# ScalarE takes the row norm of both closing LayerNorms of the first layer, and the vector sums and one TensorE block change places

## The chip, the cores and the metric

The program runs on one core of a Trainium2 chip. The time is that of the device for one execution, in microseconds (us). A second number, the span, is the stretch that the hardware profiler saw between the first and the last instruction of one profiled execution. The engines are called TensorE (PE in the profile, PEld for its weight loads), VectorE (DVE), ScalarE (ACT), GpSimd (POOL) and SyncE (SP).

## The reference

Two layers work on `x`, 4 batches of 1024 rows of 128 numbers. Each is an attention part and a feed-forward part, and each part is added back through a closing LayerNorm. The change touches only the first layer, the "front":

```python
x = x + _layernorm(_L0_attn_ref(_layernorm(x), guidance))       # "trajectories"
x = x + _layernorm(_L0_ffn_ref(_layernorm(x), W1, b1, W2, b2))  # a two-layer FFN, relu between
x = x + _layernorm(_L1_attn_ref(_layernorm(x), ...))            # 16-head attention
x = x + _layernorm(_L1_ffn_ref(_layernorm(x), ...))             # mixture of 8 experts

def _layernorm(x, eps=1e-05):
    m, v = mean(x), var(x)                                      # over the 128 numbers of a row
    return (x - m) / sqrt(v + eps)
```

`_L0_attn_ref` takes differences of neighbouring rows, weighs them by a softmax over 64 guidance vectors ("influence"), blends the two, and sums a window of the last 8 with position weights, divided by the sum of the weights.

## The kernel before, in words

A batch is 8 tiles of 128 rows, rows on the partitions. Each engine has a program written out by hand, and semaphores join them; nothing reorders instructions at run time, so an engine that waits holds up all that stands behind it in its program.

The front is one loop over `b` from 0 to 4, run by TensorE, VectorE and ScalarE alike. Round `b` does the trajectories of batch `b` and the FFN of batch `b - 1` (`ffn` in the code), mixed on each engine. So round 0 holds trajectories alone, rounds 1 to 3 hold both, and round 4 holds the FFN of batch 3 alone. Then the second layer's attention begins (`attention_pe` and its like), which reads `xt_hi` and `xt_lo`, the normed and turned rows of the last task.

What each engine does in a round that holds both:

- **TensorE**: `differences(b)`, the transposes of the FFN's input (`x_transposed(ffn, 1)`), `products(b)`, `hidden(ffn, 0)`, `transposes(b)`, `hidden(ffn, 1)`, `outs(ffn, 0)`, `influence(b)`, `outs(ffn, 1)`, `window(b)`, and `x_transposed(ffn, 2)`, which turns the rows that the FFN has just finished, for the second layer. `differences(b)` waits until the PSUM tile `sc1`, which holds the window sums of the round before, has been read (`fr_freed`).
- **VectorE**: the statistics of the FFN's input (`ffn_rows(ffn, 1)`), the low parts of the turned rows (`lo_part`), the statistics of the next batch (`unit_rows`), `lengths(b)`, the split of the hidden activations into a high and a low half (`split_hidden`, lines 1984 and 1986), `blend_weights(b)`, `blended(b)` (line 1929, needs influence), `ffn_out` (line 1993 takes both halves of the FFN's output from PSUM into `psums`; then statistics, row norm and sum into `x`), `ffn_rows(ffn, 2)`, and `trajectories(b)` (statistics of the window sums, row norm into `yt`, sum into `x`).
- **ScalarE**: `difference_rows(b)`, the row norm of the FFN's input (`rows`, line 443), `hi_part`, `exponentials(b)`, `relu`, the row norm of the next batch, `rows(ffn, ..., 2)` and `hi_part(ffn, 2)`.

Statistics of 8 tiles are the instructions BATCH_NORM_STATS2 (line 401, or 1941 for the window sums) and BATCH_NORM_AGGREGATE, and then some ten small ones that make 1/sqrt of the variance. A row norm from factors (`ln_rows`, line 443) is 8 activations, `x * scale + bias`, with a scale and a bias for each row; `ln_factors` makes these (`fac`) on VectorE. The two closing LayerNorms before the change do without: VectorE subtracts the mean and multiplies in 8 instructions (line 450 for the FFN, in `ln_add`; line 1958 for the trajectories).

Of the kernel before, what the change touches and what calls it, by code (L numbers as in the profile page):

```python
# [18 lines left out]
ALU = mybir.AluOpType  # L19
# [3 lines left out]
P = 128  # L23
B, S, C = 4, 1024, 128
# [141 lines left out]
def mixed_stack(nc, emb, guid, f_w1, f_b1, f_w2, f_b2, wq, wk, wv, wproj, qw, kw, omega, u_in,  # L166
                m_w1, m_b1, m_w2, m_b2, gate_w, sh_w, sh_b, gamma, beta, out, k):
    with ExitStack() as ctx:
# [12 lines left out]
        def count(name, per, first=0):  # L181
            return Count(sem(name), per, first)
# [204 lines left out]
        fr_out = count("fr_ffn_done", 2)  # L387
        fr_d = sem("fr_dve_step")
        fr_freed = count("fr_window_sums_read", 1)

        TB = NT * C

# [1263 lines left out]
        def _(pe):  # L1656
# [106 lines left out]
            for b in range(B + 1):  # L1763
                ffn = b - 1
                if b < B:
                    differences(b)
                if b:
                    x_transposed(ffn, 1)
                if b < B:
                    products(b)  # L1770
                if b:
                    pe.wait_ge(s_split, SPLITS * n_front)
                    pe.wait_ge(fr_hi.sem, fr_hi.at(ffn, 1))
                    pe.wait_ge(fr_lo.sem, fr_lo.at(ffn, 1))
                    hidden(ffn, 0)
                if b < B:
                    transposes(b)
                if b:
                    hidden(ffn, 1)
                    outs(ffn, 0)  # L1780
                if b < B:
                    influence(b)
                if b:
                    outs(ffn, 1)
                if b < B:
                    window(b)
                if b:
                    x_transposed(ffn, 2)
# [5 lines left out]
        def _(act):  # L1794
# [42 lines left out]
            for b in range(B + 1):  # L1837
                ffn = b - 1
                if b < B:
                    difference_rows(b)  # L1840
                if b:
                    rows(ffn, fr_rows, 1, fr_fac, xf, 1)
                    hi_part(ffn, 1)
                if b < B:
                    exponentials(b)
                if b:
                    relu(ffn, range(8))
                if b + 1 < B:
                    act.wait_ge(fr_diff.sem, fr_diff.at(b, 2))
                    rows(b + 1, tr_rows, 1, tr_fac, xn, 0)  # L1850
                if b:
                    rows(ffn, fr_rows, 2, fr_fac, xf, 2)
                    hi_part(ffn, 2)
# [5 lines left out]
        def _(dve):  # L1859
# [72 lines left out]

            def trajectories(b, st):
                _, xb = batch_of(b)
                dve.wait_ge(fr_traj.sem, fr_traj.at(b, 1))
                dve.tensor_scalar(wsum, wk_bank[0][:, 0:NT], 1e-8, None, ALU.max).then_inc(st.sem, st.one())
                dve.wait_ge(st.sem, st.now())
                dve.reciprocal(wsum, wsum).then_inc(st.sem, st.one())
                dve.wait_ge(st.sem, st.now())
                for t in range(NT):  # L1940
                    dve.bn_stats(bst[:, t, :], sc[1][:, t * P:(t + 1) * P]).then_inc(st.sem, st.one())
                dve.wait_ge(st.sem, st.now())
                for t in range(NT):
                    dve.bn_aggr(mv[:, t, :], bst[:, t, :]).then_inc(st.sem, st.one())
                dve.wait_ge(st.sem, st.now())

                dve.tensor_tensor(ve[:, 0:NT], mv[:, :, 1], wsum, ALU.mult).then_inc(st.sem, st.one())
                dve.wait_ge(st.sem, st.now())
                dve.tensor_tensor(ve[:, 0:NT], ve[:, 0:NT], wsum, ALU.mult).then_inc(st.sem, st.one())
                dve.wait_ge(st.sem, st.now())  # L1950
                dve.tensor_scalar(ve[:, 0:NT], ve[:, 0:NT], LN_EPS, None, ALU.add).then_inc(st.sem, st.one())
                dve.wait_ge(st.sem, st.now())
                rsqrt(dve, st, NT)
                dve.tensor_tensor(rst[:, 0:NT], rst[:, 0:NT], wsum, ALU.mult).then_inc(st.sem, st.one())
                dve.wait_ge(st.sem, st.now())
                rows = tiles(rows_b[:, :])
                for t in range(NT):
                    last = dve.tensor_scalar(rows[:, t, :], sc[1][:, t * P:(t + 1) * P], mv[:, t, 0:1], rst[:, t:t + 1],
                                             ALU.subtract, ALU.mult)
                last.then_inc(fr_freed.sem, 1)  # L1960
                dve.wait_ge(fr_freed.sem, fr_freed.at(b, 1))
                dve.tensor_tensor(xb, xb, rows_b[:, :], ALU.add).then_inc(st.sem, st.one())
                dve.wait_ge(st.sem, st.now())
# [25 lines left out]
            def ffn_out(b, st):  # L1989
# [5 lines left out]
                                             fb2[:, :].unsqueeze(1).broadcast_to([P, NJ, C]), ALU.mult, ALU.add).then_inc(st.sem, st.one())  # L1995
                dve.wait_ge(st.sem, st.now())
                ln_stats(dve, st, lambda t: rows_f[:, t, :])
                rsqrt(dve, st, NT)
                ln_add(dve, st, rows_f, xb)


            st = Steps(Count(fr_d, 0), 0)
# [1 line left out]
            for b in range(B + 1):  # L2004
# [19 lines left out]
                    blended(b)  # L2024
                if b:
                    ffn_out(ffn, st)
                    ffn_rows(ffn, st, 2)
                if b < B:
                    trajectories(b, st)
            lo_part(B - 1, 2)  # L2030
            attention_dve(dve)
            moe_dve(dve)
# [31 lines left out]
```

## Time and profile before

| what | value |
|---|---|
| median of 3 runs | 1632.0 us (1630.25 to 1634.88) |
| the profiled execution's own time | 1631.72 us |
| its span | 1629.7 us |
| mean granted clock of TensorE | 0.912 of full speed |
| TensorE matmul busy | 1299.3 us, 80% of the span |
| VectorE busy | 1242.1 us, 76% |
| ScalarE busy | 890.6 us, 55% |
| GpSimd busy | 230.6 us, 14% |

The shares are means over the whole program. The front is its first sixth, and there no engine is busy all the time: the three of them wait for one another in turn, so the chain of waits tells more there than the busy shares.

### The profile page before, as it was taken

How to read it: one execution, taken by the hardware profiler on the slowest of the kernel's cores; microseconds unless marked ns; L12 is line 12 of the kernel's file. 1: busy time of each engine (PE TensorE's matmuls, PEld its weight loads, DVE VectorE, ACT ScalarE, POOL GpSimd, SP SyncE). 2: the span in 40 equal slices, each digit the busy share in tenths (PEclk: the TensorE clock that was granted, in tenths of full speed). 3: DMA queues.
4: the chain of work that ended last, by engine and by line, in shares of the span. 5: the costliest groups of instructions: out<-in, count | busy, mean ns of one | idle time of the engine just before them, and what ended most of it. 6: DMA issues, size and time to landing. Idle time of an engine off the chain costs nothing.

```text
span 1629.7 us, 36183 instructions
## 1 busy us (share of the span) xinstructions
PE 1299.3 (80%) x11615; PEld 688.1 (42%) x11615; DVE 1242.1 (76%) x3074; ACT 890.6 (55%) x1478; POOL 230.6 (14%) x250
## 2 busy tenths in 40 slices
PE   3365554379999999999999999999999339889880
PEld 2243332334343443434434343343434237777760
DVE  4778776578888888888888888888888776345555
ACT  3045233456666666666666666666666336546651
POOL 4400000000000000000000000000000054634403
PEclk9587786689999999999999999999999669999995
DMA  6400000123121121211212112121221134532111
GB/s 182 163 1 1 1 1 1 27 35 61 27 56 37 29 57 33 52 34 38 55 27 60 33 34 52 33 53 33 43 50 27 26 88 94 120 95 60 58 40 52
DMA packets 213659, 80.06 MB, mean 49 GB/s; under 512 B 181810, under 2 KB 208452, under 8 KB 212948
## 3 DMA queue, kind: packets, MB, share of 16 engines
q1 hardware_dynamic: 197332, 64.69, 18.3%
q0 software_dynamic: 4096, 8.40, 1.7%
q10 hardware_dynamic: 12160, 6.03, 1.2%
q8 instruction: 43, 0.70, 0.2%
q14 instruction: 28, 0.23, 0.0%
HBM read 16.92 MB, written 18.35 MB: 22 GB/s over the span
## 4 chain that ended last, share of the span: by engine, by line
PE 62%; DVE 15%; ACT 12%; issue 8%; POOL 1%; DMA 1%; ACTq 0%; SPq 0%; POOLq 0%; DVEq 0%
PE sc L601 14%; PE av L632 14%; PE wk L568 4%; PE wk L608 4%; ACT probs L750 3%; PE sc L1127 3%; ACT psums L715 2%; PE av L1146 2%; PE wk L539 2%; PE av L1144 2%; PE sc L1130 2%; PE wk L541 1%; PE wk L540 1%; DVE psums L860 1%; ACT psums L717 1%
## 5 line engine op out<-in xcount | busy, mean ns | idle before, releaser
L632 PE MATMUL av<-probs,v_rows 128*64 128x512 f32 (+3 forms) x1536 | 330.8, 509 | 26.0 <-ACT probs L750 26.0
L750 ACT ACTIVATE probs<-sc 128x1024 f32<-128x1024 f32 (+3 forms) x384 | 305.8, 805 | 47.2 <-PE sc L601 42.1
L601 PE MATMUL sc<-opq,opk 64*128 64x512 f16 (+3 forms) x2310 | 255.9, 327 | 12.0 <-ACT v_rows L686 11.2
L880 DVE TENSOR_TENSOR psums<-psums,probs 128x1024 f32<-128x1024 f32 (+3 forms) x256 | 219.2, 856 | 12.1 <-DVE rst L430 6.7
L601 PEld LDWEIGHTS sc<-opq,opk 64*128 64x128 f16 x2310 | 79.0, 94 | 271.2 <-issue 160.6
L1430 DVE TENSOR_TENSOR mo_hidden_lo<-mo_hidden,mo_hidden_hi 128x512 f16<-128x512 f32 x92 | 63.5, 690 | 113.7 <-ACT mo_hidden_hi L1236 113.5
L632 PEld LDWEIGHTS av<-probs,v_rows 128*64 128x64 f32 x1536 | 78.8, 135 | 123.4 <-issue 62.8
L601 PE MATMUL sc<-ramp_s,opb 64*128 64x512 f16 (+3 forms) x770 | 126.1, 324 | 0.0
L680 ACT ACTIVATE raw<-wk 128x512 f32<-128x512 f32 x136 | 80.6, 593 | 51.3 <-PE wk L541 49.3
L1008 POOL COPY wps<-wp 128x128 f32 x32 | 9.3, 292 | 688.1 <-PE wk L568 427.5
L715 ACT ACTIVATE psums<-wk 128x512 f32<-128x512 f32 x65 | 38.8, 598 | 123.6 <-PE wk L608 123.6
L1127 PE MATMUL sc<-mo_sorted,mo_w_h 128*128 128x128 f16 x368 | 86.3, 235 | 21.3 <-issue 10.0
L1232 ACT ACTIVATE mo_hidden<-sc 128x512 f32<-128x512 f32 x92 | 54.6, 593 | 88.5 <-PE sc L1130 86.0
L686 ACT ACTIVATE v_rows<-wk 128x512 f32<-128x512 f32 x66 | 39.3, 598 | 106.5 <-PE wk L552 106.5
L539 PE MATMUL wk<-wqkv_h,xt_hi 128*128 (+1 forms) x272 | 76.6, 282 | 19.3 <-ACT raw L680 11.5
L1130 PE MATMUL sc<-mo_onehot,mo_bias 128*128 x368 | 84.2, 229 | 0.2
L887 DVE TENSOR_TENSOR y<-y,wk 128x512 f32 (+1 forms) x66 | 45.0, 682 | 51.4 <-PE wk L568 51.4
L1128 PE MATMUL sc<-mo_sorted,mo_w_h 128*128 128x128 f16 x368 | 83.8, 228 | 0.0
L1129 PE MATMUL sc<-mo_sorted,mo_w_l 128*128 128x128 f16 x368 | 83.6, 227 | 0.0
L1144 PE MATMUL av<-mo_w_h,mo_hidden_hi 128*128 x368 | 79.2, 217 | 3.5 <-DVE mo_hidden_lo L1430 3.3
L1012 POOL TENSOR_SCALAR stage<-stage 128x512 f32<-128x512 f32 x16 | 23.8, 1490 | 410.5 <-DMA stage<-in_L_ffn_W 410.5
L800 DVE TENSOR_REDUCE ve<-qkn 128x32 f32<-128x2048 f32 x34 | 77.5, 2278 | 5.6 <-ACT qkn L695 5.6
(307 smaller groups left out, 3185.8 us busy)
## 6 DMA issues: line engine op xcount, KB each, us to landing
sorted_rows<-y SPq DMA_DIRECT2D x4, 1472.0 KB, 9.7
expert_rows<-mo_out_rows ACTq DMA_DIRECT2D x20, 256.0 KB, 2.3
stage<-in_L_ffn_W SPq DMA_DIRECT2D x18, 256.0 KB, 2.9
x<-in_L_attn_embeddings SPq DMA_DIRECT2D x4, 512.0 KB, 6.9
out<-x SPq DMA_DIRECT2D x3, 512.0 KB, 3.3
ramp_s<-const_ramp SPq DMA_DIRECT2D x1, 1152.0 KB, 5.9
opq<-rows SPq DMA_TRANSPOSE x66, 3.2
opk<-rows SPq DMA_TRANSPOSE x66, 3.2
```

Of the source, the lines that this page charges most:

```text
L539: pe.matmul(d, xt_hi[:, tok], wqkv[0][:, cols], start=t == 0, stop=False, skip_group_check=True)
L601: last = pe.matmul(sc[s % 2][:, e * 512:e * 512 + cols], left[half, :], right[half, :], start=n_part == 0, stop=n_part == len(passes) - 1, ...
L632: last = pe.matmul(av[c][e * D:(e + 1) * D, off:HALF], v_rows[u][:, kt, e * D:(e + 1) * D], probs[s % NPROBS][:, e, 0:HALF - off], start=k ...
L680: act.activation(raw[:, 2 * i:2 * i + 2, :, :].rearrange("p t h d -> p (t h d)"), wk_bank[w][:, :], ACT.Copy, scale=1 / WS).then_inc(at_fr ...
L750: act.activation(probs[s % NPROBS][:, :, 0:w], sc[s % 2][:, :].rearrange("p (e q) -> p e q", e=2)[:, :, 0:w], ACT.Exp).then_inc(at_exp.sem, 1)
L800: dve.tensor_reduce(ve[:, :], qkn[0][:, :, :, :].rearrange("p t h d -> p (t h) d"), AX, ALU.add).then_inc(st.sem, st.one())
L880: dve.tensor_tensor(total[:, :, off:HALF], base[:, :, off:HALF], p[:, :, 0:HALF - off], ALU.add).then_inc(at_sum.sem, 1)
L1127: pe.matmul(o, w1m[0][:, cols], xg[b % 2][:, 0, slots], start=j == 0, stop=False, skip_group_check=True)
L1128: pe.matmul(o, w1m[0][:, cols], xg[b % 2][:, 1, slots], start=False, stop=False, skip_group_check=True)
L1129: pe.matmul(o, w1m[1][:, cols], xg[b % 2][:, 0, slots], start=False, stop=False, skip_group_check=True)
L1130: last = pe.matmul(o, bhl[:, j * P:(j + 1) * P], onehot[:, bass.ds(e * P, P)], start=False, stop=True, skip_group_check=True)
L1144: pe.matmul(o, h_hi16[n % 4][:, part], w2m[0][:, cols], start=i % 4 == 0 and j == 0, stop=False, skip_group_check=True)
```

## The change

The `ln_add` of the FFN and the last lines of `trajectories` no longer norm rows on VectorE. VectorE makes factors into two more slots of `fac`, and ScalarE norms the rows with `ln_rows`: those of the FFN in place (`psums`), those of the trajectories from the PSUM tile `sc1` into `yt`. VectorE's sum into `x` waits for ScalarE. To leave something between factors and sum, the sums become functions of their own: the FFN's sum stands behind the statistics of the trajectories, and the trajectories' sum behind the statistics of the FFN's new rows. On TensorE, `influence(b)` goes ahead of `outs(ffn, 0)`.

```diff
@@ TensorE
                 if b:
                     hidden(ffn, 1)
-                    outs(ffn, 0)
                 if b < B:
                     influence(b)
                 if b:
+                    outs(ffn, 0)
                     outs(ffn, 1)
@@ ScalarE
                 if b:
+                    act.wait_ge(fr_out_fac.sem, fr_out_fac.at(ffn, 1))
+                    ln_rows(act, lambda t: rows_f[:, t, :], lambda t: rows_f[:, t, :], 4, fr_out_rows)
+                if b < B:
+                    act.wait_ge(fr_sum_fac.sem, fr_sum_fac.at(b, 1))
+                    ln_rows(act, lambda t: sc[1][:, t * P:(t + 1) * P], lambda t: tiles(rows_b[:, :])[:, t, :], 3, fr_freed)
+                if b:
                     rows(ffn, fr_rows, 2, fr_fac, xf, 2)
@@ VectorE, trajectories
-                dve.tensor_tensor(rst[:, 0:NT], rst[:, 0:NT], wsum, ALU.mult).then_inc(st.sem, st.one())
-                dve.wait_ge(st.sem, st.now())
-                rows = tiles(rows_b[:, :])
-                for t in range(NT):
-                    last = dve.tensor_scalar(rows[:, t, :], sc[1][:, t * P:(t + 1) * P], mv[:, t, 0:1], rst[:, t:t + 1],
-                                             ALU.subtract, ALU.mult)
-                last.then_inc(fr_freed.sem, 1)
+                dve.tensor_tensor(fac[:, 3, 0, :], rst[:, 0:NT], wsum, ALU.mult).then_inc(st.sem, st.one())
+                dve.wait_ge(st.sem, st.now())
+                dve.scalar_tensor_tensor(fac[:, 3, 1, :], mv[:, :, 0], -1.0, fac[:, 3, 0, :], ALU.mult,
+                                         ALU.mult).then_inc(fr_sum_fac.sem, 1)
+
+            def trajectories_added(b, st):
+                _, xb = batch_of(b)
                 dve.wait_ge(fr_freed.sem, fr_freed.at(b, 1))
                 dve.tensor_tensor(xb, xb, rows_b[:, :], ALU.add).then_inc(st.sem, st.one())
@@ VectorE, ffn_out
-                rsqrt(dve, st, NT)
-                ln_add(dve, st, rows_f, xb)
+                ln_factors(dve, st, 4, fr_out_fac)
+
+            def ffn_added(b, st):
+                _, xb = batch_of(b)
+                dve.wait_ge(fr_out_rows.sem, fr_out_rows.at(b, 1))
+                dve.tensor_tensor(xb, xb, rows_f.rearrange("p t c -> p (t c)"), ALU.add).then_inc(st.sem, st.one())
+                dve.wait_ge(st.sem, st.now())
@@ VectorE, the loop
                 if b:
                     ffn_out(ffn, st)
+                if b < B:
+                    trajectories(b, st)
+                if b:
+                    ffn_added(ffn, st)
                     ffn_rows(ffn, st, 2)
                 if b < B:
-                    trajectories(b, st)
+                    trajectories_added(b, st)
```

Line numbers of the changed kernel are 3 higher up to the loop of TensorE, and 9 to 18 higher behind ScalarE's. Three places show what stands where now.

TensorE in round 1, before the change, around influence (`sc<-g,probs`); `opq` and `opk` hold the first and the second half of the hidden activations, so the rows around it are the end of `outs(0, 0)` and the start of `outs(0, 1)`:

```order
L1755 MATMUL av<-fw_h,opq 128x128
L1757 MATMUL av<-fw_h,opq 128x128
L1758 MATMUL av<-fw_l,opq 128x128
L1705 MATMUL sc<-g,probs 128x128 x8
L1755 MATMUL av<-fw_h,opk 128x128
```

The same engine and round after the change; the three rows ahead of influence are the end of `hidden(0, 1)`, the two behind it the start of `outs(0, 0)`:

```order
L1747 MATMUL av<-xt_hi,fw_h 128x512
L1748 MATMUL av<-xt_lo,fw_h 128x512
L1749 MATMUL av<-xt_hi,fw_l 128x512
L1708 MATMUL sc<-g,probs 128x128 x8
L1758 MATMUL av<-fw_h,opq 128x128
L1760 MATMUL av<-fw_h,opq 128x128
```

Influence has moved ahead of 48 matmuls; both halves of `outs` now follow each other.

VectorE in round 1, before, from the end of the FFN's 1/sqrt to the first instructions of `trajectories` (the ten small ones of `ffn_rows` left out between are those of any statistics):

```order
L430 SCALAR_TENSOR_TENSOR rst<-nta,rst 128x8
L450 TENSOR_SCALAR psums<-psums,mv,rst 128x128 x8
L453 TENSOR_TENSOR x<-x,psums 128x1024
L401 BN_STATS bst<-x 128x6 x8
L405 BN_AGGR mv<-bst 128x2 x8
L407 TENSOR_SCALAR ve<-mv 128x8
```

The same place after the change: the factors of the FFN (lines 433 and 440) and at once the statistics of the trajectories,

```order
L433 SCALAR_TENSOR_TENSOR fac<-nta,rst 128x8
L440 SCALAR_TENSOR_TENSOR fac<-mv,fac 128x8
L1945 TENSOR_SCALAR sml<-wk 128x8
L1947 RECIPROCAL sml<-sml 128x8
L1950 BN_STATS bst<-sc 128x6 x8
L1953 BN_AGGR mv<-bst 128x2 x8
```

and behind these, the trajectories' factors, the FFN's sum and the statistics of the new rows:

```order
L1963 TENSOR_TENSOR fac<-rst,sml 128x8
L1965 SCALAR_TENSOR_TENSOR fac<-mv,fac 128x8
L2012 TENSOR_TENSOR x<-x,psums 128x1024
L404 BN_STATS bst<-x 128x6 x8
L408 BN_AGGR mv<-bst 128x2 x8
```

The two blocks of 8 row instructions are gone, and the sum of the FFN has the whole of `trajectories` ahead of it.

ScalarE between the last activation of `relu` in round 1 and `hi_part(0, 2)` (`xt_hi`), before:

```order
L1807 ACTIVATE probs<-av,fb 128x512 x2
L1812 ACTIVATE opk<-probs 128x512
L443 ACTIVATE v_rows<-x,fac 128x128 x16
L1799 ACTIVATE xt_hi<-wk 128x512 x2
L1822 ACTIVATE raw<-sc 128x1024
```

and after:

```order
L1815 ACTIVATE opk<-probs 128x512
L446 ACTIVATE v_rows<-x,fac 128x128 x8
L446 ACTIVATE psums<-psums,fac 128x128 x8
L446 ACTIVATE yt<-sc,fac 128x128 x8
L446 ACTIVATE v_rows<-x,fac 128x128 x8
L1802 ACTIVATE xt_hi<-wk 128x512 x2
```

The 16 activations of before were two groups of 8, for the next batch and for the FFN's new rows; the two added groups stand between them. Over the whole front ScalarE gets 64 such activations more (8 groups of 8), and VectorE has 64 row instructions fewer.

## Rows read from the trace of the kernel before

**Rows 1.** The page, first line.
```profile
span 1629.7 us, 36183 instructions
```
**Rows 2.** Stretches of the span: length, busy time (instructions) by engine, granted clock, DMA.
```profile
297.70:1629.70 1332.00, 1160.06 (x10702) 590.80 (x10702) 1036.61 (x2222) 788.69 (x1180) 194.72 (x209) 0.95 0.23 49
```
**Rows 3.** The chain that ended last, in round 2: start, length, what.
```profile
165.88 2.16 DVE qkn L1929 x8
168.65 0.70 DVE psums L1993
...
187.00 2.65 DVE yt L1958 x8
...
189.78 1.94 PE wk L1734 x8
```
**Rows 4.** VectorE in order of time, round 2: start, length, instruction [idle before <-releaser].
```profile
160.70 1.49 DVE L1986 TENSOR_TENSOR opk<-probs,opk 128x512 f16<-128x512 f32 x2
...
169.53 1.64 DVE L401 BATCH_NORM_STATS2 bst<-psums 128x6 f32<-128x128 f32 x8 [0.19 <-DVE psums L1993]
...
175.99 1.22 DVE L453 TENSOR_TENSOR x<-x,psums 128x1024 f32<-128x1024 f32 x1
177.40 1.65 DVE L401 BATCH_NORM_STATS2 bst<-x 128x6 f32<-128x128 f32 x8 [0.18 <-DVE x L453]
...
181.67 0.17 DVE L437 SCALAR_TENSOR_TENSOR fac<-mv,fac 128x8 f32<-128x8 f32 x1
181.76 0.16 DVE L1936 TENSOR_SCALAR sml<-wk 128x8 f32<-128x8 f32 x1
```
**Rows 5.** TensorE in order of time, round 2: first matmul of outs, then influence.
```profile
160.26 0.23 PE L1755 MATMUL av<-fw_h,opq 128*128 128x128 f16 x1 [3.16 <-ACT probs L1807]
...
164.67 1.16 PE L1705 MATMUL sc<-g,probs 64*128 64x128 f32 x16
```
**Rows 6.** Stretches of TensorE alone: length, busy (matmuls), granted clock, DMA.
```profile
59.13:66.27 7.14, 7.13 (x16) 0.56 1.01 426
88.10:101.96 13.86, 12.97 (x45) 0.59 0.00 0
104.58:107.37 2.79, 2.79 (x49) 1.00 0.02 6
108.46:111.15 2.69, 2.69 (x50) 1.00 0.00 0
111.15:115.17 4.02, 4.02 (x19) 1.00 0.00 0
146.16:157.10 10.94, 8.49 (x46) 1.00 0.00 1
157.10:160.26 3.16, 0.00 (x1) 1.00 0.00 0
161.00:164.30 3.30, 3.30 (x34) 0.50 0.00 0
```
**Rows 7.** In order of time, end of round 0: VectorE's row norm, then TensorE's differences.
```profile
71.55 2.64 DVE L1958 TENSOR_SCALAR yt<-sc,mv,rst 128x128 f32<-128x128 f32 x8
...
74.33 0.77 PE L1668 MATMUL sc<-v_rows,tables_s 128*128 128x128 f32 x2 [8.07 <-DVE yt L1958]
```
**Rows 8.** In order of time, rounds 2 to 4: ScalarE, VectorE and TensorE where rounds join.
```profile
181.96 3.18 ACT L443 ACTIVATE v_rows<-x,fac 128x128 f32<-128x128 f32 x8 [17.42 <-DVE fac L437]
191.85 1.09 ACT L1799 ACTIVATE xt_hi<-wk 128x512 f16<-128x512 f32 x2 [6.71 <-PE wk L1734]
...
227.15 1.65 DVE L401 BATCH_NORM_STATS2 bst<-psums 128x6 f32<-128x128 f32 x8 [0.19 <-DVE psums L1993]
...
253.26 3.18 ACT L443 ACTIVATE v_rows<-x,fac 128x128 f32<-128x128 f32 x8 [2.71 <-DVE fac L437]
...
256.50 1.97 PE L1734 MATMUL av<-ident_s,v_rows 128*128 128x128 f32 x8 [7.16 <-ACT v_rows L443]
```
**Rows 9.** Line 443 alone: count, shortest/median/longest in ns, first and last start, shapes.
```profile
L443 ACT ACTIVATE v_rows<-x,fac x96: 477/479/550, 17.0 to 292.5; 128x128 f32<-128x128 f32 x96
```

More of the change, by code:

```diff
@@ L389, in mixed_stack @@
         fr_freed = count("fr_window_sums_read", 1)
+        fr_sum_fac = count("fr_window_factors_ready", 1)
+        fr_out_fac = count("fr_ffn_factors_ready", 1)
+        fr_out_rows = count("fr_ffn_rows_normed", 1)
         TB = NT * C
```

## Prediction

> **What bounds the kernel now.** I read the stretches first. From 297.7 us on, the second layer runs for 1332 us at a granted clock of 0.95 [rows 2]; the change leaves it alone, so only the front, the first 298 us, can gain or lose, and whatever it does is handed on one for one: the chain of waits runs unbroken through its end.
>
> Next I read that chain in round 2 [rows 3]. The reader should see that from 165.88 to 189.6 us it is VectorE and nothing else: blend, the FFN's output, statistics, row norm, sum, statistics, again statistics, row norm (line 1958). Then it passes to TensorE, whose transposes (189.78) had waited for that last row norm, and whose differences of the next round stand behind them. ScalarE is idle there, but for one row norm of 3.18 us [rows 8].
>
> Last I read what is ahead of 165.88. VectorE had finished the hidden halves at 160.70 + 1.49 = 162.19 [rows 4] and waited 3.7 us for influence, which TensorE began at 164.67, because `outs(1, 0)` (160.26 on) stood ahead of it [rows 5]. TensorE itself had been idle for 3.16 us ahead of `outs` [rows 6].
>
> Call S the start of the FFN's statistics (169.53 in round 2 [rows 4]). I cost each round in two pieces: when S comes, and what lies between S and the next round.
>
> **From S to the next round, rounds 1 and 2.** Before: S to TensorE's transposes is 189.78 - 169.53 = 20.25 us. After, from rows of round 2:
> - Statistics and rsqrt, to the next instruction: 181.76 - 177.40 = 4.36 [rows 4]; the factors are out 0.08 later.
> - Trajectory statistics to the factors: line 1958 starts at 187.00 [rows 3], where now one small instruction of 0.17 stands, with the next starting 0.08 after its start: 187.08 - 181.76 = 5.32. VectorE is at S + 9.68.
> - The FFN's rows on ScalarE: factors at S + 4.44, 0.12 of handover (181.67 + 0.17 to 181.96 [rows 4, 8]), 3.18 for 8 rows and 0.06 to the next engine (253.26 to 256.50 is 3.24 [rows 8]): S + 7.80. That is 1.9 us ahead of the sum, so it costs nothing. Uncovered it costs 7.80 - 6.46 = 1.34 us, where 6.46 is 175.99 - 169.53 [rows 4].
> - Sum to next statistics 177.40 - 175.99 = 1.41, then 4.44 to the factors, then 0.12 and 3.24 to TensorE: 9.68 + 1.41 + 4.44 + 3.36 = 18.89.
> - The trajectories' rows leave ScalarE at about S + 13.1, ahead of VectorE's later sum (S + 15.45) and of TensorE. Their source is PSUM, which no ScalarE row of this shape shows; I take the 3.18 us of line 443, and 2.3 us of cover allow 0.29 us more per row, on a median of 479 ns [rows 9].
>
> So S to the transposes falls from 20.25 to 18.89: **1.36 us** in rounds 1 and 2. The chain has moved from the trajectories' row norm to the FFN's new rows.
>
> **When S comes, rounds 1 to 3.** Influence now runs in the hole ahead of `outs`; the blend starts at 162.2 and is off the chain, which goes through `outs` twice. The price of `outs` depends on TensorE's clock. In round 1 both halves ran at full clock, 2.79 and 2.69 us; in round 2 the clock fell to 0.50 from 161.0 to 164.3, and the first half took 164.67 - 160.26 = 4.41 us [rows 5, 6]. In round 1, S gains just influence's slot, 108.46 - 107.37 = **1.09**. In round 2 at full clock the halves end at 160.26 + 2.79 + 2.69 = 165.74; 0.2 later VectorE takes the second half, and 169.53 - 168.65 = 0.88 after that [rows 3, 4] comes S = 166.82: **2.71** gained. With the low clock as now it is 1.09. The fall came after 3.16 us without a matmul; influence fills 1.1 of these. I take full clock, and keep both ends. Round 3 repeats round 2.
>
> **From S of round 3 to round 4.** Before: 253.26 - 227.15 = 26.11 us to the row norm of the FFN's input [rows 8]. After: the trajectories' sum starts at S + 15.45, its factors are out at S + 21.3, but ScalarE first has `hi_part(2, 2)` in its program: 191.85 - 189.78 = 2.07 after the transposes and 1.09 long [rows 3, 8], so until S + 18.89 + 3.16 = S + 22.05. Gain **4.1**.
>
> **What it costs.** In round 0 nothing covers ScalarE: the rows were done at 71.55 + 2.64, and differences began at 74.33 [rows 7]; now 71.55 + 0.17 + 0.12 + 3.24 = 75.08, **0.75** lost. In round 4 there are no trajectories to cover the FFN's rows: **1.34** lost.
>
> A rule speaks against the move. The Trainium skill, "ScalarE: Activation LUTs", section "Rules for kernel authors", says to leave adding and multiplying to VectorE rather than ScalarE. The trace agrees as to the price by itself: 8 rows take ScalarE 3.18 us, and VectorE 2.64 even from PSUM; by the rule alone every norm that moves is a loss, as in the third rival below.
>
> **Sum.** -0.75 + (1.09 + 1.36) + (2.71 + 1.36) + (2.71 + 4.1) - 1.34 = 11.24 us. The profiled execution took 1631.72 us for a span of 1629.7 [rows 1], 0.3 under the median of 1632.0, so I forecast 1631.72 - 11.24 = **1620.5 us**, faster. Below 1627, or above 1637, a time differs from before by over 0.3% (4.9 us), about what a measurement of this kernel can tell from no change.
>
> **The rivals.**
> - *The clock falls in `outs` as it does now.* Rounds 2 and 3 gain 1.09 each: the sum is 8.0, 1623.7 us (one round only: 1622.1). For it: rounds 2 and 3 both show the fall. Against: the shorter hole.
> - *The clock is low in products and hidden too, in round 2 or 3.* Round 1 shows it: from products to the end of hidden 13.86 us at a mean clock of 0.59, against 10.94 at 1.00 [rows 6]. Each such round costs 2.9: 1623.4 or 1626.3. If round 1 should lose its low stretch instead, 1617.6.
> - *Nothing covers ScalarE* (the rule's case): all eight norms cost, 4 x 1.34 + 4 x 0.75 = 8.4, against 1.09 + 2 x 2.71 = 6.5 from TensorE's order: 1633.6. It takes rows that need over S + 9.68 - 4.44 - 0.18, 5.06 us for eight in place of 3.18. Line 443's longest of 96 is 550 ns [rows 9].
> - *Influence's move buys nothing*, since something else holds up `outs` or the blend: -0.75 + 1.36 x 2 + 4.1 - 1.34 = 4.7, 1627.0. Against: `outs` waits for ScalarE's relu at 160.26 [rows 5], which does not depend on influence.
> - *Slower: TensorE's clock stays low through rounds 1 to 3*, because its work is more bunched. Then products and hidden cost 2.9 in two rounds more, `outs` 4.41 - 2.79 = 1.62 for each of six halves, and the window 7.14 in place of 4.02 [rows 6], of which about 1.4 is slack ahead of the trajectories' statistics: 5.8 + 9.7 + 3 x 1.7 = 20.6, so 1641.1. It decides when over half of that, 11.2, comes true. Against: the stretches at 1.00 (104.58 to 115.17, 146.16 to 157.10) are those where TensorE's work is dense, and the change takes idle time away.
>
> In the same skill, "TensorE: Matmul & The Clock Gate", Part 1, it is said that where a kernel's fast clock sets in shifts between its own executions. One profile here cannot show that; if so, it speaks for a range that takes in the first two rivals.
>
> **How the numbers follow.** Forecast 0.44; fall in `outs` in one or both rounds 0.28; low products and hidden 0.09, round 1 losing its low stretch 0.05; nothing covers ScalarE 0.04; influence buys nothing 0.06; slower 0.04. Faster are the first four, 0.86, and 0.01 of the case at the edge (influence, 1627.0); same is the rest of that case and the one without cover, 0.09; slower 0.04. For 8 in 10 I go from 1616.5, a little under the round 1 case, to 1626.5, just over the second rival.
>
> **What would show it.** In the profile after: VectorE's FFN sum (line 2012) should start without a wait, 9.7 us after S, and its trajectory sum (line 1971) too; in round 4 line 2012 should wait some 3.3 us for ScalarE. The blend should start right behind the last hidden half, and the window behind the second `outs`. Transposes (line 1737) should come 18.9 us after S, released by ScalarE's rows. A granted clock under 1.00 between `outs` and the window decides between forecast and first rival. It would be wrong if VectorE waits at line 2012 in rounds 1 to 3, or if the stretch behind the front, 1332 us now, grows.

## Result and the profile after

The changed kernel takes 1623.1 us (median of 5 runs, 1620.2 to 1624.4) against 1633.6 (median of 5 runs beside them, 1630.3 to 1636.3): a ratio of 0.9933, 95% interval 0.9914 to 0.9951, or 10.5 us faster. The forecast was 1620.5 in a range of 1616.5 to 1626.5. The profiled execution took 1623.1 us.

The page's first line, which answers to [rows 1], and the stretch behind the front, which answers to [rows 2]:

```profile
span 1621.3 us, 36191 instructions
```

```profile
285.51:1621.30 1335.79, 1162.79 (x10702) 592.79 (x10702) 1037.13 (x2222) 788.90 (x1180) 195.60 (x209) 0.94 0.24 49
```

The second layer starts at 285.51 us in place of 297.70, so the front has gained 12.19 us. But the stretch behind it, which the change leaves alone, took 1335.8 us in place of 1332.0, at a granted clock of 0.94 in place of 0.95; so the span shows 8.4.

VectorE in round 2, in order of time (start, length, instruction, idle before and its releaser), which answers to [rows 4]:

```profile
157.56 2.15 DVE L1938 SCALAR_TENSOR_TENSOR qkn<-sc,sml,raw 128x128 f32<-128x128 f32 x8
160.23 0.69 DVE L2002 SCALAR_TENSOR_TENSOR psums<-av,fb 128x512 f32<-128x512 f32 x1 [0.52 <-PE av L1761]
162.91 0.69 DVE L2002 SCALAR_TENSOR_TENSOR psums<-av,fb 128x512 f32<-128x512 f32 x1 [1.99 <-PE av L1761]
163.79 1.65 DVE L404 BATCH_NORM_STATS2 bst<-psums 128x6 f32<-128x128 f32 x8 [0.19 <-DVE psums L2002]
...
168.08 0.17 DVE L440 SCALAR_TENSOR_TENSOR fac<-mv,fac 128x8 f32<-128x8 f32 x1
...
173.40 0.17 DVE L1965 SCALAR_TENSOR_TENSOR fac<-mv,fac 128x8 f32<-128x8 f32 x1
173.48 1.22 DVE L2012 TENSOR_TENSOR x<-x,psums 128x1024 f32<-128x1024 f32 x1
174.88 1.65 DVE L404 BATCH_NORM_STATS2 bst<-x 128x6 f32<-128x128 f32 x8 [0.18 <-DVE x L2012]
...
179.16 0.17 DVE L440 SCALAR_TENSOR_TENSOR fac<-mv,fac 128x8 f32<-128x8 f32 x1
179.25 1.22 DVE L1971 TENSOR_TENSOR x<-x,yt 128x1024 f32<-128x1024 f32 x1
```

S, the start of the FFN's statistics, is now 163.79. From there to 179.25 VectorE waits for no other engine: the FFN's sum (line 2012) starts at S + 9.69 and the trajectories' sum (line 1971) at S + 15.46, both without idle time ahead of them. Ahead of S it waits for the two halves of `outs` (0.52 and 1.99 us), and no longer for influence: the blend (157.56, line 1938; line 1929 before the change) starts without idle time ahead of it, where it had waited 3.69 us before.

ScalarE in the same order, rounds 0 and 2 to 4, which answers to the rows of line 443 (now 446) in [rows 8]:

```profile
71.36 2.90 ACT L446 ACTIVATE yt<-sc,fac 128x128 f32<-128x128 f32 x8 [30.83 <-DVE fac L1965]
...
168.28 3.18 ACT L446 ACTIVATE psums<-psums,fac 128x128 f32<-128x128 f32 x8 [8.29 <-DVE fac L440]
173.60 2.90 ACT L446 ACTIVATE yt<-sc,fac 128x128 f32<-128x128 f32 x8 [2.14 <-DVE fac L1965]
179.45 3.18 ACT L446 ACTIVATE v_rows<-x,fac 128x128 f32<-128x128 f32 x8 [2.94 <-DVE fac L440]
...
240.56 3.18 ACT L446 ACTIVATE v_rows<-x,fac 128x128 f32<-128x128 f32 x8
```

In round 2 the moved rows (168.28 and 173.60) end at 171.46 and 176.50, two and almost three us ahead of VectorE's sums. Eight rows whose source is PSUM take 2.90 us, not 3.18. The `v_rows` group at 179.45 is what TensorE waits for next:

```profile
74.41 0.77 PE L1671 MATMUL sc<-v_rows,tables_s 128*128 128x128 f32 x2 [8.53 <-ACT yt L446]
...
152.48 1.16 PE L1708 MATMUL sc<-g,probs 64*128 64x128 f32 x16
155.71 0.23 PE L1758 MATMUL av<-fw_h,opq 128*128 128x128 f16 x1 [2.07 <-ACT probs L1810]
...
162.71 0.44 PE L1718 MATMUL sc<-qkn,tables_s 128*128 128x128 f32 x2
...
182.69 1.97 PE L1737 MATMUL wk<-ident_s,v_rows 128*128 128x128 f32 x8 [15.96 <-ACT v_rows L446]
```

These TensorE rows of the changed kernel answer to those in [rows 3, 5, 7]. Transposes come at 182.69, which is S + 18.90 (before, S + 20.25), released by ScalarE. Influence runs in the hole ahead of `outs`, and the window (162.71) stands right behind the second half. The hole is 2.07 us in place of 3.16, yet the clock still falls. TensorE's stretches (length, busy and matmuls, granted clock, DMA) for products to hidden and the first half of `outs` in round 1, and for the two halves in round 2, which answer to [rows 6]:

```profile
86.75:97.70 10.95, 8.51 (x48) 1.00 0.00 0
100.86:105.12 4.26, 4.26 (x48) 0.61 0.02 4
...
155.71:160.03 4.32, 4.32 (x49) 0.60 0.01 4
160.03:162.71 2.68, 2.68 (x52) 1.00 0.00 0
```

In round 2 the first half of `outs` takes 4.32 us at 0.60, as before (4.41), against 2.79 at full clock. In round 1 the low stretch has changed places: products and hidden are now at 1.00 (10.95 us in place of 13.86 at 0.59), and the first half of `outs`, at full clock before, takes 4.26.

Piece by piece, from the marks of the two traces (us gained; T is the start of the transposes of the new rows):

| piece | forecast | measured |
|---|---|---|
| round 0, start of the differences (74.33, now 74.41) | -0.75 | -0.08 |
| round 1, differences to S (37.90, now 34.52) | 1.09 | 3.38 |
| rounds 1 and 2, S to T (20.25, now 18.90) | 1.36 each | 1.35 each |
| round 2, T to S (37.05, now 35.96) | 2.71 | 1.09 |
| round 3, T to S (37.37, now 35.91) | 2.71 | 1.46 |
| S of round 3 to S of round 4 (50.25, now 45.35) | 4.1 | 4.90 |
| round 4, S to T (15.66, now 16.92) | -1.34 | -1.26 |
| front | 11.24 | 12.19 |
| behind the front | 0 | -3.8 |

### The profile page after: what moved, and what is told of

It is laid out like the page before. It is cut to its first block, busy times and chain, and to the rows that moved or that the text cites. A ratio compares the mean times of both kernels' runs of the same rounds, so it can differ in the third digit from the quotient of the medians.

```text
span 1621.3 us, 36191 instructions
## 1 busy us (share of the span) xinstructions
PE 1294.9 (80%) x11615; PEld 687.2 (42%) x11615; DVE 1225.6 (76%) x3018; ACT 915.0 (56%) x1542; POOL 231.5 (14%) x250
## 3 DMA queue, kind: packets, MB, share of 16 engines
HBM read 16.92 MB, written 18.35 MB: 22 GB/s over the span
## 4 chain that ended last, share of the span: by engine, by line
PE 61%; DVE 14%; ACT 13%; issue 9%; POOL 1%; DMA 1%; ACTq 0%; SPq 0%; DVEq 0%; POOLq 0%
PE sc L604 14%; PE av L635 13%; PE wk L571 4%; PE wk L611 4%; ACT probs L753 3%; PE sc L1130 3%; ACT psums L718 2%; PE av L1149 2%; PE wk L542 2%; ACT v_rows L446 2%; PE av L1147 2%; PE sc L1133 2%; ACT psums L720 1%; PE wk L543 1%; PE wk L544 1%
## 5 line engine op out<-in xcount | busy, mean ns | idle before, releaser
L1130 PE MATMUL sc<-mo_sorted,mo_w_h 128*128 128x128 f16 x368 | 86.4, 235 | 21.3 <-issue 10.5
```

The lines of the kernel that those rows point to most:

```text
L1130: pe.matmul(o, w1m[0][:, cols], xg[b % 2][:, 0, slots], start=j == 0, stop=False, skip_group_check=True)
```

## Experiments

The differences are against the changed kernel where nothing else is said. "Second layer" is the first matmul behind the front (297.70 before, 285.51 after).

**1 and 2: one part alone.** `e1_order_only` is the kernel before with only TensorE's new order:

```diff
                     hidden(ffn, 1)
-                    outs(ffn, 0)
                 if b < B:
                     influence(b)
                 if b:
+                    outs(ffn, 0)
                     outs(ffn, 1)
```

`e2_scalar_only` is the changed kernel with these lines put back, so that TensorE has its old order and only VectorE's and ScalarE's part of the change is left.

> The kernel before, with only influence ahead of both halves of outs; VectorE still norms the rows. Theory (two separate gains; the chain ahead of S goes through outs): the FFN's statistics start about 1.1 us earlier in each of rounds 1 to 3, up to 3.4 in a round whose products and hidden come back to full clock; from S to the transposes nothing changes (20.25 us). The second layer begins at 292 to 294.5 us in place of 297.7, and the kernel is 3.3 to 6 us faster than before. Rival (VectorE is the bound of the front, and order on TensorE is worth nothing while it still norms the rows): the second layer begins at 297 to 298, time as before.

> The changed kernel with the old order on TensorE (half of outs, influence, half of outs). Theory: S to the transposes stays 18.9 us in rounds 1 and 2, and S of round 3 to the next row norm 22.0; S itself comes as late as before. The second layer begins at 289 to 291.5 us (285.5 after the whole change, 297.7 before), 6 to 8.5 us faster than before. Rival (the gain is TensorE's order): 295 or later, at most 3 us faster.

Measured: order alone 1626.6 us (1624.7 to 1634.8), ratio 0.9966 (0.9946 to 0.9986); ScalarE's part alone 1630.3 (1628.3 to 1635.8), ratio 0.9981 (0.9967 to 0.9995). By the ratios that is 5.6 and 3.1 us, 8.7 together against 10.9 for both; the intervals are wide, since the times of each kernel differ by 7 to 10 us from run to run, and the first one's mean clock lies between 0.901 and 0.913. S to T settles which part does what: 20.28 with the order alone, 18.91 with ScalarE alone (round 1). What lies between T and S does not repeat: in these two profiles it takes 37.90 and 39.20 us in round 2, where the kernel before took 37.05. TensorE's mean clock there is 0.75 in both, against 0.89 before. The second kernel's round 2:

```profile
131.74:170.94 39.20, 32.67 (x217) 0.75 0.00 1
```

So both expectations missed at the second layer, which begins at 295.62 and 297.50 us, later than said; the gain of ScalarE's part alone is also smaller than said, about what its rival gave. How much of the whole gain is TensorE's order, and how much needs both parts, stays open.

**3 and 4: the cover taken away, and the engine changed back.** `e3_sums_at_once` leaves the norms on ScalarE but puts the FFN's sum right behind its own statistics:

```diff
                     ffn_out(ffn, st)
-                if b < B:
-                    trajectories(b, st)
-                if b:
                     ffn_added(ffn, st)
                     ffn_rows(ffn, st, 2)
                 if b < B:
+                    trajectories(b, st)
                     trajectories_added(b, st)
```

On ScalarE the new rows (`rows(ffn, fr_rows, 2, ...)`) go ahead of the trajectories' to match. `e4_vector_norms` keeps both new orders, but VectorE norms the rows from the factors, ahead of each sum. Here are the FFN's lines; the trajectories' are alike, and ScalarE's two groups are gone:

```diff
+                dve.wait_ge(fr_out_fac.sem, fr_out_fac.at(b, 1))
+                ln_rows_dve(lambda t: rows_f[:, t, :], lambda t: rows_f[:, t, :], 4, fr_out_rows)
                 dve.wait_ge(fr_out_rows.sem, fr_out_rows.at(b, 1))
```

> The changed kernel, but each sum on VectorE stands right behind the statistics of its own task, as in the kernel before, so that nothing covers ScalarE (ScalarE norms the FFN's new rows ahead of the trajectories' then). Theory (ScalarE's rows are only free under other work of VectorE): VectorE waits 3.3 us at the FFN's sum and some 3 us at the trajectories' sum in rounds 1 to 3; S to the transposes 22.0 us in place of 18.9, S of round 3 to the next row norm 28 in place of 22.0; the second layer begins at 297 to 299 us, and the time is that of before within 2 us. Rival (4.8 us of VectorE's work less in each round is the gain, wherever the sums stand): begins by 289 us, at least 7 us faster than before.

> The changed kernel, but VectorE norms the rows itself, from the same factors, right ahead of each sum; the order of the sums and TensorE's order stay. Theory: the order of sums alone gains nothing without ScalarE: S to the transposes is 18.9 + 2.2 = 21.1 us (20.25 before the change), S of round 3 to the next row norm 26.1 as before; rounds 0 and 4 get back 0.5 and 1.3 us. The second layer begins at 291.5 to 293 us, 4.5 to 6 us faster than before, all from TensorE's order. Rival (the sums' order is the gain and ScalarE adds nothing): begins at 284 to 287 us.

Measured: 1636.8 us (1632.5 to 1638.7), ratio 1.0018 (1.0007 to 1.0028), second layer at 297.53; and 1633.1 (1630.3 to 1634.6), ratio 0.9992 (0.9981 to 1.0002), second layer at 294.95. The first is 2.9 us slower than before by its ratio, a little more than the 2 us said; the second, from which 4.5 to 6 us were expected, cannot be told from the kernel before. VectorE in round 2 of the first (factors, then the sum) and of the second (the row norms, then the sum):

```profile
170.73 0.17 DVE L440 SCALAR_TENSOR_TENSOR fac<-mv,fac 128x8 f32<-128x8 f32 x1
174.15 1.23 DVE L2012 TENSOR_TENSOR x<-x,psums 128x1024 f32<-128x1024 f32 x1 [3.25 <-ACT psums L446]
```

```profile
176.78 2.13 DVE L2007 TENSOR_SCALAR psums<-psums,fac 128x128 f32<-128x128 f32 x8
178.94 1.23 DVE L2016 TENSOR_TENSOR x<-x,psums 128x1024 f32<-128x1024 f32 x1
```

Without cover VectorE stands for 3.25 us at the sum: S to T is 21.98 in round 1 and 21.96 in round 2, 3.08 and 3.06 above the changed kernel, and S of round 3 to S of round 4 is 51.44 in place of 45.35. These three (3.08, 3.06, 6.1) are the 12.0 us by which the second layer comes later, but for 0.2. So the same instructions on the same engines gain or lose by where the sums stand. With the norms on VectorE and the order kept, S to T is 21.08 and 21.42 us, more than the 20.25 before the change, and S of round 3 to S of round 4 is 50.18, as before: the new order of the sums gains nothing there without ScalarE. The second layer comes at 294.95, later than expected, because T to S was 38.1 in round 2 of that profile, 2.1 more than in the changed kernel, at a clock of 0.74 in place of 0.89.

This weighs the rule named in the prediction (the Trainium skill, "ScalarE: Activation LUTs", section "Rules for kernel authors", adding and multiplying to VectorE): here the kernel that follows it takes 1633.1 us and the one that breaks it 1623.1, since VectorE is the chain between S and T. Where nothing covers ScalarE the trace agrees with it, as the third experiment and the eighth show.

**5 to 7: the clock.** Does TensorE's clock stay up when its idle stretches are filled? Matmuls whose results nothing reads fill these holes. `e5_fill_outs` fills the hole ahead of `outs`, `e6_fill_long` the long one ahead of the transposes, `e7_fill_all` these two and the one ahead of the transposes of the next input (`x_transposed(ffn, 1)`):

```diff
+            def warm(o, n):
+                for _ in range(n):
+                    pe.matmul(o, fw1[0][:, 0:P], fw1[0][:, 0:HID], start=True, stop=True)
...
+                    if b > 1:
+                        warm(av[0][:, :], 10 if b < B else 16)
                     x_transposed(ffn, 1)
...
                     influence(b)
+                    if b:
+                        warm(sc[1][:, 0:512], 9)
...
+                    warm(sc[0][:, 0:512], 64 if b < B else 72)
                     x_transposed(ffn, 2)
```

> The changed kernel with 9 matmuls of 512 columns (constants, into a PSUM tile that is free there, results unused) on TensorE between influence and the first half of outs in rounds 1 to 3; they fill the 2.06 us in which TensorE waits for ScalarE's relu. Theory (the fall of the clock in outs comes from the idle hole ahead of it, so the 2.71 us that were forecast for rounds 2 and 3 are there to be had): the first half of outs takes 2.8 us in place of 4.3, S comes 1.5 us earlier in each of three rounds, the second layer begins at 281 us in place of 285.5, some 4.5 us faster than the changed kernel. Rival (the clock falls for what came earlier, the thin stretch of hidden): the first half of outs stays at 4 us or more, time of the changed kernel within 1 us.

> The changed kernel with 64 such matmuls (72 in round 4) in the long hole between the window (in round 4: outs) and the transposes of the FFN's new rows, 16 us in which TensorE has nothing to do. Theory (idleness is what lowers the clock): transposes take 1.1 us in place of 1.97, differences run at full clock and save some 1.4 us more, in rounds 2 and 3; round 4's hidden and the head of the second layer save 1 to 2 us each: 6 to 9 us faster than the changed kernel, and the times of the runs lie closer together. Rival (the matmuls stand in the way: with the clock low they last twice as long and hold up the transposes): transposes come later than 19.5 us after S, slower than the changed kernel by 3 us or more.

> The two fillings together, and 10 such matmuls (16 in round 4) ahead of the transposes of the FFN's input in rounds 2 to 4. Theory: the clock stays at 1.00 from round 2 on; 9 to 14 us faster than the changed kernel (about 1610 to 1614 us), and the runs spread over 3 us or less, since what differs from run to run is TensorE's clock in the front. Rival (the spread and the level come from the second layer): not more than 3 us faster, spread as before, 4 to 10 us.

Measured: 1620.4 us (1619.0 to 1621.8), ratio 0.9914 (0.9892 to 0.9936); 1623.8 (1622.2 to 1625.6), 0.9942 (0.9920 to 0.9963); 1610.6 (1610.0 to 1614.7), 0.9865 (0.9841 to 0.9889). TensorE's stretches in the first, transposes to `outs` and `outs` to S; in the second, T to S and ten us of its products and hidden; in the third, T to S in rounds 2 and 3:

```profile
130.15:157.00 26.85, 23.11 (x110) 0.75 0.00 1
157.00:165.91 8.91, 8.91 (x122) 1.00 0.01 2
```

```profile
127.56:164.50 36.94, 31.49 (x217) 0.77 0.01 1
140.00:150.00 10.00, 9.25 (x34) 0.50 0.00 0
```

```profile
126.07:158.10 32.03, 28.85 (x236) 1.00 0.01 2
177.00:209.11 32.11, 28.67 (x236) 1.00 0.01 2
```

The first two expectations missed. With its hole filled `outs` ran at 1.00, as expected, but the low clock came in products and hidden, and T to S stayed at 35.76. With the long hole filled it came there too (36.94). The second layer begins at 287.83 and 284.97, against 285.51 unfilled; so the first kernel's lower time is not a gain of the front in its profile, where the stretch behind was 1332.2 us in place of 1335.8. Only with all three filled did the clock stay at 1.00 from T to S, which fell to 32.0 and 32.1, with the second layer at 273.43. So a low stretch of TensorE's clock cost 3.7 to 4.9 us a round in the three places where it was seen, and a single hole filled only moved it. The third kernel beats both kernels; its runs spread over 4.7 us, more than the 3 expected.

**8: VectorE where nothing covers.** `e8_vector_ends` norms round 0's trajectories and batch 3's FFN on VectorE, as before; the core of it:

```diff
-                if b:
+                if b and ffn < B - 1:
                     act.wait_ge(fr_out_fac.sem, fr_out_fac.at(ffn, 1))
                     ln_rows(act, lambda t: rows_f[:, t, :], lambda t: rows_f[:, t, :], 4, fr_out_rows)
-                if b < B:
+                if b and b < B:
                     act.wait_ge(fr_sum_fac.sem, fr_sum_fac.at(b, 1))
```

> The changed kernel, but VectorE norms the rows itself, as before the change, in the two places where nothing covers ScalarE: the trajectories of round 0 and the FFN of round 4. Theory: round 0 gets back 0.5 us and round 4 1.3 us; the second layer begins 1.8 us earlier, about 283.7 us, and the kernel is 1.8 us faster than the changed one, as far as the clock falls out alike. Rival (the uncovered rows cost nothing, since TensorE's differences or transposes come later for another reason): no difference in either place.

Measured: 1620.1 us (1618.8 to 1623.2), ratio 0.9922 (0.9899 to 0.9944), second layer at 282.78. The sum of round 4 in the changed kernel, and the norm and sum in this one:

```profile
268.24 0.17 DVE L440 SCALAR_TENSOR_TENSOR fac<-mv,fac 128x8 f32<-128x8 f32 x1
271.66 1.23 DVE L2012 TENSOR_TENSOR x<-x,psums 128x1024 f32<-128x1024 f32 x1 [3.25 <-ACT psums L446]
```

```profile
266.76 2.14 DVE L453 TENSOR_SCALAR psums<-psums,mv,rst 128x128 f32<-128x128 f32 x8
268.93 1.23 DVE L456 TENSOR_TENSOR x<-x,psums 128x1024 f32<-128x1024 f32 x1
```

The wait of 3.25 is gone; S to T in round 4 is 15.66 again, as before the change (1.26 less). Round 0's differences come 0.94 earlier, but not all of that is the norm. VectorE's first instruction for the trajectories of round 0, which waits for TensorE's window and which the edit does not touch, in the changed kernel and in this one:

```profile
65.92 0.17 DVE L1945 TENSOR_SCALAR sml<-wk 128x8 f32<-128x8 f32 x1 [6.52 <-PE wk L1726]
```

```profile
65.33 0.17 DVE L1945 TENSOR_SCALAR sml<-wk 128x8 f32<-128x8 f32 x1 [5.70 <-PE wk L1726]
```

This start is 0.59 earlier by itself; from it to the differences the norm gives back 0.35 (8.14 in place of 8.49; 8.03 before the change). So both costs of the sum are there, that of round 0 at 0.35 to 0.46 us, smaller than the 0.75 forecast. In the whole time the intervals of this kernel and the changed one overlap; the marks decide.

**9: both.** `e9_filled_ends` is `e7_fill_all` with the eighth's edit, and 66 for 72 fillings in round 4.

> All fillings of the earlier run (66 in place of 72 in round 4) and VectorE's own norm in the two uncovered places, rounds 0 and 4. Theory (the two gains have nothing to do with each other): 1.8 us faster than with the fillings alone (1610.5): about 1608.8 us, the second layer begins at about 271.7 us. Rival (with the clock full, TensorE's or ScalarE's part ends last there, so VectorE's shorter way buys nothing): 1610.5 us within 0.5.

Measured: 1611.4 us (four runs from 1607.4 to 1614.3), ratio 0.9853 (0.9830 to 0.9876). That does not tell it from `e7_fill_all`, so the 1.8 us more that were expected are not shown. Round 4's S to T is 15.66 against 16.90, but the profiled run, the longest of the four, lost 4.4 us in round 1 (S at 111.59 against 107.16), at a clock of 0.75 against 0.96 with the same fillings; its second layer begins at 278.43, not at the 271.7 expected. 1607.4 is the lowest time of all runs.

**10 and 12: the kernel before, filled too.** What is the change worth when TensorE's clock is full either way? `e10_before_filled` has the fillings of `e7_fill_all` in the kernel before, with other counts, since its holes are longer; `e12_before_filled_more` has still more:

```diff
-                        warm(av[0][:, :], 10 if b < B else 24)
+                        warm(av[0][:, :], 11 if b < B else 33)
                     x_transposed(ffn, 1)
...
-                    warm(sc[0][:, 0:512], 70 if b < B else 68)
+                    warm(sc[0][:, 0:512], 78 if b < B else 75)
                     x_transposed(ffn, 2)
```

> The kernel before, with the same kind of fillings in its own holes (14 matmuls ahead of outs, 70 or 68 ahead of the transposes of the new rows, 10 or 24 ahead of those of the FFN's input), so that both kernels can be compared at full clock. Theory (what the change moves is worth 8.4 us by itself: 3 x 1.09 from influence's slot, 2 x 1.35 + 4.1 from S to the next round, less 0.5 and 1.3): 8 to 9 us slower than the changed kernel with fillings (1610.5), so about 1619 us, and from S to the transposes 20.25 us as without fillings. Rival (a good part of the measured 10.5 us was the clock, or the change needs it): 5 us apart or less, about 1615; or 11 and more, 1622 and up.

> The kernel before with longer fillings (78 and 75 matmuls in the long holes, 11 and 33 ahead of the transposes of the FFN's input), since with the shorter ones the clock still fell in its differences. Theory (the change is worth 8.4 us by itself, the rest of the distance between the two filled kernels was the clock in the differences): with the clock at 1.00 in rounds 2 and 3, from the transposes to S it takes 33.2 us (32.1 in the filled changed kernel and 1.09 for influence's slot), from S to the transposes 20.25; the second layer begins at 281 to 283 us (273.4 in the filled changed kernel), and the time is 8 to 9.5 us above 1610.5, about 1619.5 us. Rival (the old order loses more than a slot even at full clock): transposes to S 34.5 us or more at a clock of 1.00, second layer at 285 us or later.

Measured: 1625.7 us (1622.1 to 1628.4), ratio 0.9949 (0.9932 to 0.9967); 1624.6 (1619.7 to 1625.7), 0.9943 (0.9930 to 0.9955). Both stand 14 to 15 us above `e7_fill_all`, more than the 8 to 9.5 expected. Transposes and differences of round 2 in the tenth, then in the twelfth 26 us of round 1, and 36 us of each of rounds 2 and 3, which hold T to S but for its last 2 us or so:

```profile
128.34:137.50 9.16, 9.16 (x49) 0.81 0.00 0
```

```profile
74.00:100.00 26.00, 22.25 (x88) 0.66 0.00 1
127.90:163.90 36.00, 31.32 (x228) 1.00 0.01 1
182.00:218.00 36.00, 32.45 (x244) 1.00 0.00 0
```

The tenth's fillings ended too early (TensorE was idle for 2.20 us ahead of T), and its clock still fell (0.81). The twelfth holds 1.00 in rounds 2 and 3, from T to S. Its second layer begins at 288.69, 15.3 us behind that of `e7_fill_all`. Of that, 5.2 is round 1, of which 1.1 was expected; its clock there is low (0.66, against 0.93 in `e7_fill_all`), and neither kernel has a filling ahead of that round's first stretches. S of round 3 to S of round 4 takes 5.8 more, of which 4.1 was expected. S to T is 1.36 longer in each of two rounds, as without fillings. T to S is 33.18 in round 3, 1.07 above, as expected, but 34.57 in round 2, 2.54 above, as the rival said. There VectorE is what is late, with TensorE at full clock (its copy of the differences, then the first products, in the twelfth):

```profile
143.01 1.22 DVE L1902 COPY qkn<-sc 128x1024 f32<-128x1024 f32 x1
```

```profile
144.29 2.00 PE L1687 MATMUL wk<-gnt,qkn 128*128 128x64 f32 x16 [0.87 <-DVE qkn L1902]
```

The copy comes 11.2 us after T, and products wait 0.87 for it; in `e7_fill_all` it comes 7.9 after T. In round 3, where VectorE has no next batch to prepare, it waits for TensorE again. So at full clock the change is worth some 1.5 us more in round 2 than influence's slot, through VectorE; without fillings that round gained 1.09. That TensorE's low clock had hidden the rest is argued, not shown. Without what rounds 1 and 4 have above the expected, the distance is an estimated 9.5 to 11 us by these marks; it stays open closer than that, as those rounds differ in clock between the two kernels.

**11: the changed kernel once more.**

> The changed kernel once more, on the chip of the two others. Theory: 1621 to 1624.5 us as before, in two groups some 4 us apart where the clock falls out differently in the front, 12 us above the filled kernel. Rival (chips differ more than the clock does): outside 1619 to 1627.

Measured: 1623.2 us (1621.6 to 1624.9), ratio 0.9932 (0.9915 to 0.9949), every mark of the front within 0.1 us of the first profile, and 1335.7 us behind it. But for one run (1624.9) that is the range expected.

## Why the prediction was right, and where it was not

**What carried.** The chain of S to T moved as forecast: 20.25 to 18.90 (18.89 said), in both rounds, and so in every kernel that norms on ScalarE with the trajectories' statistics between. The chain goes through the FFN's new rows, VectorE waits at neither sum in rounds 1 to 3, and line 2012 waits 3.25 us in round 4 (3.3 said). Experiment 3 shows that the cover is the reason, and experiment 4 that it is VectorE's relief: taken away, they give back 12.0 and 9.4 us at the second layer (2.1 of the latter in the stretch at low clock). S of round 3 to round 4's row norm is 21.96 (22.05 said).

**The step that failed** is "I take full clock" in `outs`: the term of 2.71 in rounds 2 and 3 measured 1.09 and 1.46. The first rival's mechanism is what happened; the shorter hole (2.07 us) did not keep the clock up (0.60 in the first half, 4.32 us in round 2). The prediction's argument under its last rival, that the stretches at full clock are the dense ones, does not fit its own rows: in [rows 6] two stretches without a pause stand at 0.56 and 0.50, and one that is busy for 8.49 of 10.94 us at 1.00. Experiment 5 shows that even a filled hole would not have brought the 2.71: the low stretch moves.

**Mis-sized the other way.** Round 1 gained 3.38 for 1.09: its low stretch left products and hidden (2.91) and went to `outs` (-1.47); the start of the differences to that of the products took 1.43 less; influence's move and the wait ahead of `outs` together gave 0.5. The prediction had the first as part of a rival at 0.05. Round 0 cost 0.08 at the differences for 0.75, as its eight rows from PSUM took 2.90, not 3.18, and its statistics began 0.4 earlier; from the factors on it was 3.25 against the forecast's 3.53. From S of round 3 to S of round 4 it was 4.90 for 4.1: 0.75 came between the row norm and S, where TensorE's clock was 0.80 in place of 0.75.

**Behind the front.** The prediction said that it would be wrong if this stretch grew, and in the profiled execution it did, by 3.8 us, on code that the change does not touch. Whether the change has a part in that is open: over all profiles taken the stretch is between 1332.0 and 1336.4 us, 1332.2 with `e5_fill_outs`, which has the change, and 1334.9 and 1333.7 with the filled kernels before, which have not. The one profile of the kernel before is the lowest of all, and its run (1631.7) stood under the median of the runs beside the changed kernel (1633.6); but the changed kernel gave 1335.8 and, in experiment 11, 1335.7. Why TensorE's clock differs there is open too. In this pair of profiles the front's gain was not handed on one for one, as the prediction has it.

So the time lies 2.6 us above the forecast and near the first rival's 1623.7, but not by its sum: the front gained 12.2 where that rival said 8.0, and the profiled stretch behind lost 3.8. That the front came within 1 us of the forecast is in part luck: rounds 2 and 3 fell short by 2.9, and rounds 0, 1 and the way from S of round 3 to S of round 4 made up for it with 3.8. Of the other rivals, the second did not come (products and hidden ran at 1.00 in rounds 2 and 3), nor the third, since ScalarE was covered in rounds 1 to 3; experiment 3, which takes that cover away, came to 2.9 us above before, where the rival said 1.9. Influence's move buys something: alone it gains 2.3 to 8.8 us (experiment 1). Low clock throughout did not come (0.89 to 0.90 in rounds 1 to 3, up to S).

The clock is not a property of the kernel alone: ten runs of experiment 1 have mean clocks from 0.901 to 0.913. The Trainium skill, "TensorE: Matmul & The Clock Gate", Part 1, says that where the fast clock sets in varies between runs of one kernel; the spread of experiment 1 fits that without showing the place, while the front of experiment 11 repeated to 0.1 us.

## What to carry to other kernels

A row-wise step that is dearer on ScalarE is still a gain where VectorE is the chain, if another task's work stands between factors and sum: cost each place by its cover, and leave it on VectorE where there is none. Price a shorter hole on TensorE by both clocks, for all stretches of the round, since the low one moves; filling one hole may buy nothing in the front where filling all buys much. Take the profiled execution's untouched stretch as a measured number with its own spread.

## What was not expected of the hardware

Eight `ACTIVATE` of 128x128 took 2.90 us from PSUM to SBUF and 3.18 from SBUF. A low stretch of the clock kept its cost within 1.2 us when its place changed: T to S was 35.96, 35.76 and 36.94 us with no hole, one and the other filled, and 32.03 with three (round 2); TensorE was busy for 1356.0 us in place of 1294.9, and the median time was 12.6 us less.
